# A gated cross-attention layer: when the first weight pieces are dequantized

## What was changed

`N_CAST`, the number of pieces cast inside the last attention block, goes from 4 to 3, and `N_ZERO = 4` names the number of pieces whose zeros are subtracted there. In that block `take_zero` stands before `split_p` instead of behind it. GpSimd subtracts pieces 4 to 7 ahead of the loop, and ScalarE casts pieces 3 to 5 ahead of the loop and 6 and 7 at unit 1 of the first pass. In the first pass the remaining pieces, and those of the next pass, follow at every eighth unit from unit 0 (GpSimd) or 5 (ScalarE), as in all later passes, where before they followed at every fifth from 0 or 3.

```diff
-        N_CAST, FIRST_EVERY = 4, 5
+        N_ZERO, N_CAST = 4, 3
...
         def due(c, u, late, last):
-            every = FIRST_EVERY if c == 0 else 8
-            j, at = (u - late) // every, (u - late) % every
-            if c == 0:
-                n = N_CAST + j
-                return [] if u < late or at or n >= NPC + NGU else [(n // NPC, n % NPC)]
+            j, at = (u - late) // 8, (u - late) % 8
             if u < late or at or j >= NPC:
                 return []
...
                     if s == 2:
                         set_residual(b)
+                    if b == B - 1 and s < N_ZERO:
+                        take_zero(0, s)
                     split_p(b, s)
-                    if b == B - 1:
-                        take_zero(0, s)
...
+            for n in range(N_ZERO, NGU):
+                take_zero(0, n)
...
-                    if b == B - 1 and s:
+                    if b == B - 1 and 1 <= s <= N_CAST:
                         cast_piece(0, s - 1, 0)
...
             act.wait_ge(s_kept, 2)
-            cast_piece(0, N_CAST - 1, 0)
+            for n in range(N_CAST, NGU - 2):
+                cast_piece(0, n, 0)
             take_scales(0, 0)
...
                     if u % QU < 2:
                         start(c, u, par)
+                    if first and u == 1:
+                        cast_piece(0, NGU - 2, 0)
+                        cast_piece(0, NGU - 1, 0)
...
-                    for cc, n in due(c, u, 3 if first else 5, last):
-                        cast_piece(cc, n, cc % 2)
+                    for cc, n in due(c, u, 5, last):
+                        cast_piece(cc, n, 1 - par if n < NGU else par)
```

## The program it belongs to

```python
def reference(x, ctx_4096, g_xattn, g_ffn, ...):
    # x, ctx_4096: (16, 128, 1024) float32; gate_w, up_w: (1024, 3584) int32; down_w: (3584, 1024) int32
    x = x + tanh(g_xattn[0]) * xattn(layernorm(x), ctx_4096, Wq, bq, Wk, bk, Wv, bv, Wo, bo)
    x = x + tanh(g_ffn[0]) * ffn(layernorm(x), gate_w, gate_z, gate_s, up_w, up_z, up_s, down_w, down_z, down_s)
    return x

# xattn: 8 heads over the 128 channels; each of the 1024 positions attends to a window of 16.
# ffn: every weight is (integer - zero) * scale, in groups of 128 rows of the weight
def ffn(x, ...):
    gate = silu(x @ gate_proj)
    up = x @ up_proj
    return (gate * up) @ down_proj
```

## Where the time went without the edit

| | before |
|---|---|
| median of 3 runs | 1667.65 us (1659.23 to 1675.56) |
| the profiled execution | 1659.23 us, span 1657.4 us |
| PE busy | 1572.5 us (95%) |
| VectorE (DVE) busy | 1514.7 us (91%) |
| GpSimd (POOL) busy | 1453.6 us (88%) |
| ScalarE (ACT) busy | 989.3 us (60%) |
| zero subtractions on GpSimd | 263.8 us, 168 of them |
| casts of gate and up pieces (w_int) on ScalarE | 69.9 us, 112 of them |

### Profiler output for the unedited kernel

One profiled execution on the slowest core, in us unless ns is written; L12 is line 12 of the kernel. 1 busy time (PEld: TensorE's weight loads), 2 busy tenths in 40 slices (PEclk: granted clock), 3 DMA queues, 4 the chain that ended last, 5 costly groups with the idle time before them and its releaser, 6 DMA issues.

```text
span 1657.4 us, 40469 instructions
## 1 busy us (share of the span) xinstructions
PE 1572.5 (95%) x16614; PEld 804.7 (49%) x16614; DVE 1514.7 (91%) x1482; ACT 989.3 (60%) x1134; POOL 1453.6 (88%) x892
## 2 busy tenths in 40 slices
PE   6899999997789999999999999999999999999995
PEld 4577667665433444444444444444444444444444
DVE  5688888785889999999999999999999999999996
ACT  4678777776454555555555555555555555555542
POOL 4577677667698999999999999999999999999975
PEclk9899999998999999999999999999999999999998
DMA  5656666664331222222222222222222222222127
GB/s 124 163 145 162 155 170 151 153 158 112 125 98 55 77 76 77 75 73 72 74 76 78 76 77 77 77 76 72 71 76 76 77 77 77 77 77 77 42 96 295
DMA packets 162354, 166.66 MB, mean 101 GB/s; under 512 B 11918, under 2 KB 127310, under 8 KB 162154
## 3 DMA queue, kind: packets, MB, share of 16 engines
q1 hardware_dynamic: 161018, 163.74, 34.8%
q10 hardware_dynamic: 1152, 0.33, 0.1%
HBM read 113.92 MB, written 16.78 MB: 79 GB/s over the span
## 4 chain that ended last, share of the span: by engine, by line
PE 82%; issue 5%; POOL 5%; DVE 4%; SPq 2%; ACT 1%; DMA 1%; ACTq 0%; POOLq 0%; DVEq 0%
PE bank L1127 62%; PE bank L1036 3%; PE bank L1025 3%; POOL oacc L569 3%; DVE acc L917 2%; PE bank L1068 2%; PE bank L988 2%; PE bank L999 2%; PE bank L984 2%; PE bank L992 2%; PE bank L1046 1%; PE bank L1015 1%; PE bank L996 1%; PE bank L1004 1%; POOL raw_z L511 1%
## 5 line engine op out<-in xcount | busy, mean ns | idle before, releaser
L917 DVE SCALAR_TENSOR_TENSOR acc<-bank,scale,acc 128x1024 f32<-128x1024 f32 x784 | 950.7, 1273 | 13.9 <-PE bank L1127 8.9
L1127 PE MATMUL bank<-xT,w_int 128*128 128x512 f16 x3584 | 848.0, 380 | 13.6 <-ACT d_part L754 5.4
L569 POOL TENSOR_TENSOR oacc<-oacc,d_part 128x1024 f32<-128x1024 f32 x336 | 794.0, 2363 | 33.6 <-ACT d_part L754 17.8
L754 ACT ACTIVATE d_part<-bank,scale 128x1024 f32<-128x1024 f32 x336 | 373.5, 1112 | 379.1 <-PE bank L1127 367.0
L1127 PEld LDWEIGHTS bank<-xT,w_int 128*128 128x128 f16 x3584 | 349.5, 98 | 440.2 <-DVE acc L917 8.8
L1127 PE MATMUL bank<-h_hi,d_int 128*128 128x512 f16 x896 | 340.0, 379 | 9.7 <-ACT d_part L754 3.0
L1127 PE MATMUL bank<-h_lo,d_int 128*128 128x512 f16 x896 | 339.6, 379 | 0.0
L511 POOL TENSOR_TENSOR raw_z<-raw_w,raw_z 128x512 int32<-128x512 int32 x168 | 263.8, 1570 | 8.2 <-DMA raw_z<-in_L_ffn_gate_z_dram 4.5
L1127 PEld LDWEIGHTS bank<-h_hi,d_int 128*128 128x128 f16 x896 | 87.3, 97 | 149.9 <-DVE acc L917 26.8
L938 DVE SCALAR_TENSOR_TENSOR oacc<-bank,scale,oacc 128x1024 f32<-128x1024 f32 x112 | 142.6, 1273 | 2.9 <-PE bank L1127 2.9
L635 ACT ACTIVATE pT<-bank 96x1024 f16<-96x1024 f16 x128 | 123.5, 1019 | 31.7 <-PE bank L1036 31.5
(11 more groups left out here) (82 smaller groups left out, 1385.4 us busy)
## 6 DMA issues: line engine op xcount, KB each, us to landing
raw_w<-in_L_ffn_gate_w_dram SPq DMA_DIRECT2D x56, 256.0 KB, 3.0
raw_z<-in_L_ffn_gate_z_dram SPq DMA_DIRECT2D x56, 256.0 KB, 3.7
raw_w<-in_L_ffn_up_w_dram SPq DMA_DIRECT2D x56, 256.0 KB, 3.0
raw_z<-in_L_ffn_up_z_dram SPq DMA_DIRECT2D x56, 256.0 KB, 3.7
raw_w<-in_L_ffn_down_w_dram SPq DMA_DIRECT2D x56, 256.0 KB, 2.8
raw_z<-in_L_ffn_down_z_dram SPq DMA_DIRECT2D x56, 256.0 KB, 3.4
vt<-vn_hl SPq DMA_DIRECT2D x64, 192.0 KB
vt<-vn_hl SPq DMA_DIRECT2D x64, 160.0 KB
```

What stands on the lines that cost most here:

```text
L569: nc.gpsimd.tensor_tensor(into, into, part, ALU.add).then_inc(d_added, 1)
L754: nc.scalar.activation(d_part[:, (count(0, x, False) - 1) % 2, :], pair[slot][:, :, :].rearrange("p h r -> p (h r)"), ACT.Copy, scale=scal ...
L917: nc.vector.scalar_tensor_tensor(out=into, in0=pair[u % 4][:, :, :].rearrange("p h r -> p (h r)"), scalar=scale[:, par, i, m, k:k + 1], in ...
L1127: last = nc.tensor.matmul(dst[:, h, :], weights, rows_of(h, part), start=(part == 0), stop=(part == 1))
```

## A guess before measuring

No engine is full where the change acts: PE, VectorE, ScalarE and GpSimd wait for each other in turn. 9 us lost less 6 to 7 regained, about 2.5 us on 1667.65, gives 1670 us, range 1658 to 1684.

## On the chip

The edit cost 0.62% of the run time.

The changed kernel took 1679.85 us in the median of 20 runs (1671.22 to 1690.14), beside 1668.98 us (1659.23 to 1683.88) of the kernel before in as many: a ratio of 1.0062, with a 95% interval of 1.0041 to 1.0084. It is slower by about 10.4 us (6.8 to 14.0). Its profiled execution took 1665.99 us, with a span of 1664.2 us, 6.8 us more than the profiled one of before. Both profiled executions are short ones: that of before is the shortest of its 20 runs, and that of after, taken apart from the 20, is shorter than all of them.

What follows compares the result with a forecast made beforehand.

Steps and rivals of the forecast that it cites:

- The order in the last attention block: In the last attention block, split_p moves back about 8.3 us, about 3.7 us stays, the loop starts 3.5 us later.
- The start of the first pass: By its tenth unit the pass is 8 to 10 us behind: first eviction 421.99 to 432, norm_row 426.91 to about 437.
- The regain: In three first-pass stretches VectorE idled 6.8 us while ScalarE waited for GpSimd's subtractions; 6 us expected back, perhaps a little more.
- The prediction's way to a slower kernel: GpSimd's oacc additions limit 464 to 472, nothing regained; 9 us plus some 6 lost, 1683 us; slower by over 1%: 0.10.
- a lower clock of PE at the start: Longer waits at the start lower PE's granted clock; with nothing regained, 9 us and some 6 more are lost.

## Review

### Why the prediction was right in its direction and range, and too small in its sum

The prediction gave 1670 us (1658 to 1684), as 9 us lost at the start of the first pass and 6 to 7 regained within it. The measured 1679.85 us lies in the range and within 1%, but the loss was about twice the one forecast. The main cause of the 10 us: ahead of the first pass and at its start, dequantization was put in front of work that others wait for (the split of the probabilities now waits for loads of weight pieces, and ScalarE's first evictions stand behind casts), and in the traces this costs 16 to 19 us, of which the sparser pieces give back 9. The range was taken from the scatter of the repeats, so it would have held for any loss up to some 16 us: that it held says little about the sum, whose loss was sized at about half.

**The order in the last attention block was sized well.** The prediction said that the split of the probabilities, moved behind the zero subtraction of piece 0, would wait for that piece's load and that 3.7 us of it would stay. With only that order changed, the stretch from the zero subtraction of piece 0 to the first unit of the loop took 28.8 us for 25.1: 3.7 us. The match is in part luck. By the splits 3.7 us stood at the second step, as reckoned; then came 1.7 us with a wait for piece 2, and 1.5 us went again behind the last split, and the prediction had neither.

**A second delay there was missed.** The prediction had no term for a later load of piece 3. The constant that went from 4 to 3 also ends the list of pieces that are loaded ahead of the store of a finished row, so the load of piece 3 was issued at 410.54, behind that store, and GpSimd waited 5.29 us for it ahead of the last split. The stretch took 32.3 us; with this load alone put back it took 28.8. So 3.5 us come from a line that the diff does not show (in another trace with the late load, that of the changed kernel with every fifth unit put back, the stretch took 34.8). The loop starts 7.2 us late, not 3.5.

**The start of the first pass was sized too small.** The prediction had the first pass 8 to 10 us behind by its tenth unit, the late start among it, with ScalarE's first eviction and norm_row (its normalization of output row 14) each some 10 us late. Counted from the zero subtraction of piece 0, the first eviction was 13.6 us late and norm_row 7.2 + 8.9 = 16.1 us. In the part behind the first unit the mechanism was the one forecast, casts on ScalarE that wait for GpSimd and for loads: norm_row came 14.9 us behind the first unit, for 6.0 before. The first `h_lo`, GpSimd's subtraction of which there is one to a quarter of the pass, came 42.2 us behind it, for 30.5 in the profile of before and 33.4 in two other kernels with the same program there (one with only the order ahead changed, one with only the later pieces spread), so this part costs 9 to 12 us. With the attention block as before and all the rest of the change kept, it was still 43.2, and with only ScalarE's casts moved behind its first evictions besides, 37.1. That shows 6 us of it as the casts', by the traces; the times of these two kernels, 0.9997 and 0.9981 of before, do not tell them apart. The rest is not isolated; in that run the casts of pieces 6 and 7 still held ScalarE up for 4.10 and 1.62 us. The Trainium skill, TensorE: Matmul & The Clock Gate, Architectural detail, says that ScalarE's and VectorE's queues are strictly first in, first out; the traces agree, as norm_row, whose inputs were ready, started at 439.68, when the cast of piece 7 ahead of it was done.

**The regain was right in kind and a little larger.** The prediction expected 6 us and perhaps a little more from pieces at every eighth unit. The second and third quarter took 24.0 and 21.1 us for 28.0 and 26.9, and the fourth 1.0 us more: 8.8 us. The kernel before with its pieces only spread to every sixth unit had 25.2 and 22.1, and took 0.9961 (0.9940 to 0.9982) of the time, 6.5 us less. Between the second and third `h_lo` (the third quarter) five zero subtractions stood before (26.9 us), four in the spread kernel (22.1), three after the change (21.1) and one in the kernel with every fifth unit put back (20.0). The step from five to four is 4.8 us, that from four to three 1.0, while a zero subtraction takes 1.27 us. The prediction had VectorE idle while ScalarE waits for GpSimd's subtractions, and the trace of before has that: in its third quarter ScalarE's casts waited 13.2 us for them, and at 502.70 PE had waited 2.65 us for an eviction that stood behind such a cast (wait 3.12 us). GpSimd itself was busy for 8.26 of the 10 us from 500 to 510, with a wait of 1.74 us for ScalarE: the engines wait for each other, and GpSimd is not simply full. With three subtractions, PE was busy for 8.43 to 10.00 of every 10 us from 480 to 510. This chain is read from the timeline; what the runs show is that spacing alone brings the gain. The change also puts each cast of the first pass five units behind its subtraction and not three, and no run takes that apart; the spread kernel, with three, gained all the same.

**The prediction's way to a slower kernel, that nothing is regained, falls**, as 8.8 us were. Its other half, a lower clock of PE at the start, did happen: the granted clock was 0.66 from 430 to 450 us, that is the lower of the two levels (1.2 and 2.4 GHz) for some two thirds of the stretch, and 1.00 before. Ahead of it PE had little to do: 3.01 of 10 us busy in 410 to 420, and a wait of 4.32 us for ScalarE's first eviction ahead of the unit at 433.45. How much of the 9 to 12 us it makes was not isolated. An estimate: PE was busy for 5.18 + 8.24 = 13.4 us in these 20, which at the full clock would be 0.66 of that, 8.9 us, if the low clock fell evenly on its work; so the clock can stand for about 4.6 us there.

The sum by the traces, 7.2 for the late start of the loop, 11.7 for its start and 8.8 back, is 10.1 us, and the timed difference 10.4 (6.8 to 14.0). That they agree so closely is in part luck: with 33.4 us in place of 30.5 for the start in the kernel before, the sum would be 7.2, which is in the interval too. The changed kernel with its attention block put back took 0.9997 (0.9970 to 1.0024) of the time before: there only the loss at the loop's start and the regain are left, and they cancel within the interval.

### What to carry to other kernels

Where engines run their programs in order, moving a piece of work ahead moves everything behind it: look up what stands next in that engine's program, who waits for it, and whether the moved work's input has landed by then. When a constant changes, look for it in the programs that the diff leaves alone, the loads above all, as it may reorder a queue. And when a stage loses time to bunched side work, try spreading the same work first: here that alone gave 6.5 us, while spreading it further and moving four of the sixteen pieces to the start of the stage, with the attention block left as before, gave nothing (0.9997 of the time, 0.9970 to 1.0024).

### What the runs showed that was not expected

The cost of the side work was not in proportion to its amount: between the second and third `h_lo` 26.9 us with five zero subtractions, 22.1 with four, 21.1 with three and 20.0 with one. Between the first and second the step is smaller and does not repeat: 28.0 us with five before and 26.2 with five in the changed kernel with every fifth unit put back, 25.2 with four, 24.0 with three. So the count alone does not set it; what else does was not isolated.

The same program at the start of the first pass took 30.5 us in one execution and 33.4 us in two kernels that differ from it elsewhere, and the granted clock differed too. The stretch of 10 us in which the loop's first unit starts (420.93 and 432.50), in the kernel before and in the spread one:

```profile
420.00:430.00 10.00, 8.71 (x120) 5.01 (x121) 7.62 (x10) 5.59 (x9) 6.55 (x8) 1.00 0.36 100
```

```profile
430.00:440.00 10.00, 7.75 (x101) 3.49 (x100) 4.23 (x7) 6.27 (x10) 4.15 (x6) 0.67 0.21 57
```

The clock was 1.00 in the one and 0.67 in the other. A pair of units (eight 512-column matmuls) takes 1.89 us in the timeline of before at 420.93, 2.69 in the spread kernel at 432.50, and 3.57 at 430.10 in the changed kernel with piece 3's load put back. Differences of 3 us there may thus come with the clock. Ahead of the loop the marks repeat better: 24.9 to 25.1 us in the four kernels with the attention block of before, 28.8 in both with the new order and the early load, 32.3 and 34.8 in the two with the late load.
